# Expert outputs weighted at evacuation and added to their tokens' rows in memory; repeated weight pieces not fetched again

### Which function is being tuned?

```python
xn = layernorm(x)                          # x: (2, 8192, 1024) float32
# attention, 16 heads of 64, over the 8192 tokens of a sequence
q, k, v = xn @ Wq + bq, xn @ Wk + bk, xn @ Wv + bv
ctx = softmax(q @ k.T / sqrt(64)) @ v
y = xn + ctx @ Wo + bo
attn = (y - mean(y)) * rsqrt(var(y) + 1e-3) * gamma + beta
# 8 experts, each token goes to the 2 most probable
probs = softmax(xn @ gate_w)
p, idx = top_k(probs, 2);  p = p / sum(p)
gate, up = split(xn @ gate_up_w[e])        # 1024 -> 2 x 2048, per expert e
expert_out[e] = (silu(gate) * up) @ down_w[e]      # 2048 -> 1024
x = x + attn + sum_k(p[k] * expert_out[idx[k]])
```

### What was edited?

A small memory tensor `slot` of 5888 rows holds, for each slot, the number of its token and its weight. It is filled with a row number past the end and a weight of zero, 32 indirect transfers write the chosen tokens' entries, and it is read back once, all during the attention stage. The evacuations of the down product then multiply each row by the weight of its slot. GpSimd issues two indirect transfers for each block that add the 256 rows to the rows of their tokens in the output; rows whose number is past the end are skipped. The add of a block waits for the evacuations of that block and for the add of the block before; a buffer half of `yst` is written again only when its add has landed. They are issued ahead of piece 4 of the block after next. The tensor `y`, its stores, the gathers and the combination of the 16 tiles are gone. A block whose expert is that of the block before gets row numbers past the end for its weight pieces: its indirect fetches are still issued as before, 276 in all, but skip every row, so the ring keeps what it holds. (The pieces of block 0 and the first piece of block 1 are always fetched, as they stand in the ring in another order.)

```diff
@@ -130,7 +133,7 @@
     d_wsc = nc.dram_tensor("wsc", [EXPERTS * 128 * NPIECE, 4 * D], BF16, kind="Internal").ap()
     d_xno = nc.dram_tensor("xno", [Q, D], BF16, kind="Internal").ap()
     d_xs = nc.dram_tensor("xs", [NBK * BT, D], BF16, kind="Internal").ap()
-    d_y = nc.dram_tensor("y", [NBK * BT, D], F32, kind="Internal").ap()
+    d_slot = nc.dram_tensor("slot", [NBK * BT, 2], F32, kind="Internal").ap()
     d_out = nc.dram_tensor("out", [Q, D], F32, kind="ExternalOutput").ap()
     with ExitStack() as ctx:
...
@@ -375,34 +380,12 @@
                     out=xtb[:, (b % 3) * DC * BT:(b % 3 + 1) * DC * BT].rearrange("p (c n) -> p c n", c=DC),
                     in_=d_xs[b * BT:(b + 1) * BT, :]).then_inc(d_xb[b % 3], 16)
-            def store_block(b):
-                E.wait_ge(v_y0, b + 1)
-                E.dma_start(out=d_y[b * BT:b * BT + 128, :], in_=yst[:, 0:D]).then_inc(d_yw[0], 16)
-                E.wait_ge(a_y, b + 1)
-                E.dma_start(out=d_y[b * BT + 128:(b + 1) * BT, :], in_=yst[:, D:2 * D]).then_inc(d_yw[1], 16)
-
             for b in range(NBK):
                 if b >= 3:
                     E.wait_ge(t_gu, 8 * (b - 2))
                 load_block(b)
-                if b >= 2:
-                    store_block(b - 2)
-            store_block(NBK - 2)
-            for i in range(2):
-                E.wait_ge(d_ow[i], 16 * TQ // 2)
-            for t in range(2):
-                E.dma_start(out=base[:, t * D:(t + 1) * D], in_=d_out[t * 128:(t + 1) * 128, :]).then_inc(d_ba[t], 16)
-            store_block(NBK - 1)
-            for t in range(2, TQ):
-                E.wait_ge(d_fo[t % 2], 16 * (t // 2))
-                E.dma_start(out=base[:, (t % 2) * D:(t % 2 + 1) * D],
-                            in_=d_out[t * 128:(t + 1) * 128, :]).then_inc(d_ba[t % 2], 16)
             for i in range(2):
...
@@ -441,6 +424,18 @@
                     E.indirect_dma_start(
                         out=d_xs, out_offset=bass.IndirectOffsetOnAxis(ap=idx[:, t:t + 1], axis=0),
                         in_=xo, in_offset=None).then_inc(d_sx[t % 2], 16)
+            E.wait_ge(v_tk, 3)
+            E.dma_start(out=d_slot.rearrange("(p n) o -> p (n o)", p=128), in_=slots[:]).then_inc(d_si, 16)
+            E.wait_ge(d_si, 16)
+            for t in range(TQ):
+                for k, idx in enumerate((idxa, idxb)):
+                    E.indirect_dma_start(
+                        out=d_slot, out_offset=bass.IndirectOffsetOnAxis(ap=idx[:, t:t + 1], axis=0),
+                        in_=chosen[:, k, t, :], in_offset=None).then_inc(d_sw, 16)
+            E.wait_ge(d_sw, 16 * 2 * TQ)
+            E.dma_start(out=slots3, in_=d_slot.rearrange("(b p) o -> p b o", p=128)).then_inc(d_sl, 16)
...
+            last_row = E.to_reg(EXPERTS * 128 * NPIECE - 1)
...
             def load_piece(i):
                 b, pc = pieces[i]
                 if i >= NRING:
                     ob, op = pieces[i - NRING]
@@ -481,8 +478,8 @@
                 sl = i % NRING
                 E.indirect_dma_start(
                     out=ring[:, sl * 4 * D:(sl + 1) * 4 * D], out_offset=None, in_=d_wsc,
-                    in_offset=bass.IndirectOffsetOnAxis(ap=widx[:, b * NPIECE + pc:b * NPIECE + pc + 1], axis=0)
-                ).then_inc(d_w[sl], 16)
+                    in_offset=bass.IndirectOffsetOnAxis(ap=widx[:, b * NPIECE + pc:b * NPIECE + pc + 1], axis=0),
+                    bounds_check=last_row, oob_is_err=False).then_inc(d_w[sl], 16)
...
+            last_token = E.to_reg(Q - 1)
+            def add_block(b):
+                E.wait_ge(v_y0, b + 1)
+                E.wait_ge(a_y, b + 1)
+                for i in range(2):
+                    if b:
+                        E.wait_ge(d_yw[i], 16 * b)
+                for i in range(2):
+                    E.indirect_dma_start(
+                        out=d_out, out_offset=bass.IndirectOffsetOnAxis(ap=slot_row[:, 2 * b + i:2 * b + i + 1], axis=0),
+                        in_=yst[:, i * D:(i + 1) * D], in_offset=None, compute_op=ALU.add,
+                        bounds_check=last_token, oob_is_err=False).then_inc(d_yw[i], 16)
+            E.wait_ge(v_sr, 1)
+            for i in range(2):
+                E.wait_ge(d_ow[i], 16 * TQ // 2)
             for i in range(NRING, len(pieces)):
+                b, pc = pieces[i]
+                if pc == 4 and b >= 2:
+                    add_block(b - 2)
                 load_piece(i)
-            for i in range(2):
-                E.wait_ge(d_yw[i], 16 * NBK)
-            for t in range(TQ):
-                if t >= 2:
-                    E.wait_ge(v_cmb, t - 1)
-                for idx, dst, landed in ((idxa, yga, d_ga), (idxb, ygb, d_gb)):
-                    E.indirect_dma_start(
-                        out=dst[:, (t % 2) * D:(t % 2 + 1) * D], out_offset=None, in_=d_y,
-                        in_offset=bass.IndirectOffsetOnAxis(ap=idx[:, t:t + 1], axis=0)).then_inc(landed[t % 2], 16)
+            add_block(NBK - 2)
+            add_block(NBK - 1)
...
+                    E.wait_ge(d_sl, 16)
                     if b:
                         E.wait_ge(d_yw[1], 16 * b)
-                    E.activation(yst[:, D:D + 512], acc[2], AF.Copy)
-                    E.activation(yst[:, D + 512:2 * D], acc[3], AF.Copy).then_inc(a_y, 1)
-            for t in range(TQ):
-                E.wait_ge(v_cmb, t + 1)
-                E.dma_start(out=d_out[t * 128:(t + 1) * 128, :],
-                            in_=base[:, (t % 2) * D:(t % 2 + 1) * D]).then_inc(d_fo[t % 2], 16)
+                    w = slots3[:, 2 * b + 1, 1:2]
+                    E.activation(yst[:, D:D + 512], acc[2], AF.Copy, scale=w)
+                    E.activation(yst[:, D + 512:2 * D], acc[3], AF.Copy, scale=w).then_inc(a_y, 1)
...
+                E.tensor_copy(ebs[:, 0:1], eb[:, 0:1])
+                E.tensor_tensor(out=same[:, 1:NBK], in0=eb[:, 1:NBK], in1=eb[:, 0:NBK - 1],
+                                op=ALU.is_equal).then_inc(v_ro, 1)
+                n += 1
+                E.wait_ge(v_ro, n)
+                E.scalar_tensor_tensor(out=ebs[:, 1:NBK], in0=same[:, 1:NBK], scalar=PAST_END, in1=eb[:, 1:NBK],
+                                       op0=ALU.mult, op1=ALU.add).then_inc(v_ro, 1)
+                n += 1
+                E.wait_ge(v_ro, n)
                 E.tensor_tensor(out=widx[:].rearrange("p (b s) -> p b s", s=NPIECE),
-                                in0=eb[:].unsqueeze(2).to_broadcast([128, NBK, NPIECE]),
-                                in1=rcon[:, RC_P:RC_I].unsqueeze(1).to_broadcast([128, NBK, NPIECE]), op=ALU.add)
+                                in0=ebs[:].unsqueeze(2).to_broadcast([128, NBK, NPIECE]),
+                                in1=rcon[:, RC_P:RC_I].unsqueeze(1).to_broadcast([128, NBK, NPIECE]),
+                                op=ALU.add).then_inc(v_ro, 1)
+                n += 1
+                E.wait_ge(v_ro, n)
+                E.tensor_add(widx[:, NPIECE:NPIECE + 1], eb[:, 1:2], rcon[:, RC_P:RC_P + 1])
...
-                E.tensor_reduce(wta[:], by_token(prod), AX.X, ALU.add).then_inc(v_ro, 1)
+                E.tensor_reduce(chosen[:, 0, :, 1], by_token(prod), AX.X, ALU.add).then_inc(v_ro, 1)
                 n += 1
                 E.wait_ge(v_ro, n)
                 E.tensor_sub(prod[:], routw[:], prod[:]).then_inc(v_ro, 1)
                 n += 1
                 E.wait_ge(v_ro, n)
-                E.tensor_reduce(wtb[:], by_token(prod), AX.X, ALU.add).then_inc(v_ro, 1)
+                E.tensor_reduce(chosen[:, 1, :, 1], by_token(prod), AX.X, ALU.add).then_inc(v_ro, 1)
...
+            E.wait_ge(d_sl, 16)
+            E.tensor_copy(slot_row[:], slots3[:, :, 0]).then_inc(v_sr, 1)
...
+                    E.wait_ge(d_sl, 16)
                     if b:
                         E.wait_ge(d_yw[0], 16 * b)
-                    E.tensor_copy(yst[:, 0:512], acc[0])
-                    E.tensor_copy(yst[:, 512:D], acc[1]).then_inc(v_y0, 1)
-            for t in range(TQ):
-                sl = slice((t % 2) * D, (t % 2 + 1) * D)
-                E.wait_ge(d_ba[t % 2], 16 * (t // 2 + 1))
-                E.wait_ge(d_ga[t % 2], 16 * (t // 2 + 1))
-                E.scalar_tensor_tensor(out=base[:, sl], in0=yga[:, sl], scalar=wta[:, t:t + 1], in1=base[:, sl],
-                                       op0=ALU.mult, op1=ALU.add).then_inc(v_c1, 1)
-                E.wait_ge(d_gb[t % 2], 16 * (t // 2 + 1))
-                E.wait_ge(v_c1, t + 1)
-                E.scalar_tensor_tensor(out=base[:, sl], in0=ygb[:, sl], scalar=wtb[:, t:t + 1], in1=base[:, sl],
-                                       op0=ALU.mult, op1=ALU.add).then_inc(v_cmb, 1)
+                    w = slots3[:, 2 * b, 1:2]
+                    E.tensor_scalar(out=yst[:, 0:512], in0=acc[0], scalar1=w, scalar2=None, op0=ALU.mult)
+                    E.tensor_scalar(out=yst[:, 512:D], in0=acc[1], scalar1=w, scalar2=None,
```

(42 more changed lines are left out.)

### Where does the old version spend its time?

The page is one execution under the profiler, slowest core; times in us unless marked ns, Lnnn a source line. Parts: engine busy times, 40 slices in busy tenths (PEclk is TensorE's granted clock), DMA queues, the critical chain, the costliest instruction groups (busy, mean ns, idle before and its releaser), DMA issues.

```text
span 3621.3 us, 83297 instructions; the slowest of 8 cores (3526.1 to 3621.3 us)
## 1 busy us (share of the span) xinstructions
PE 3079.7 (85%) x34274; PEld 1876.0 (52%) x34274; DVE 669.3 (18%) x1092; ACT 2219.9 (61%) x2505; POOL 457.5 (13%) x533
## 2 busy tenths in 40 slices
PE   4589988999999999999998887799698697699850
PEld 3345444555555555555554443476466475477630
DVE  5621111111111111111110005611011011011113
ACT  5689888999999999999998994211011010011100
POOL 1003100000000000000001002322122121122212
PEclk9799999999999999999999998899899898899985
DMA  8985899665555555555557002599999999999958
GB/s 245 301 272 176 165 148 155 137 132 139 140 126 140 139 135 141 133 131 139 124 145 200 2 2 105 160 298 286 222 323 253 231 322 224 234 306 329 272 198 275
DMA packets 162458, 688.80 MB, mean 190 GB/s; under 512 B 60944, under 2 KB 61072, under 8 KB 97968
## 3 DMA queue, kind: packets, MB, share of 16 engines
q0 software_dynamic: 73072, 454.33, 47.1%
q1 hardware_dynamic: 86720, 220.75, 25.7%
q10 hardware_dynamic: 2304, 8.39, 0.6%
HBM read 698.21 MB, written 182.98 MB: 243 GB/s over the span
## 4 chain that ended last, share of the span: by engine, by line
PE 69%; DMA 10%; ACT 9%; issue 6%; DVE 4%; another core or an unknown queue 1%; POOL 0%; DVEq 0%; ACTq 0%; SPq 0%; POOLq 0%
PE psB L635 17%; PE psA L617 16%; PE psA L727 16%; ACT pt L796 8%; PE psK L540 6%; PE psV L548 5%; DMA ring<-wsc,widx 5%; PE psB L748 4%; PE psK L748 2%; PE psV L748 2%; DMA out<-base 1%; PE psK L544 1%; PE psB L698 1%; DMA xst<-x 1%
## 5 line engine op out<-in xcount | busy, mean ns | idle before, releaser
L796 ACT ACTIVATE pt<-psA 128x1024 bf16<-128x1024 f32 x2048 | 1900.5, 1058 | 79.3 <-PE psA L617 65.8
L635 PE MATMUL psB<-vx,pt 128*128 128x65 bf16 x16384 | 864.7, 195 | 28.6 <-DVE cx L1081 13.5
L635 PEld LDWEIGHTS psB<-vx,pt 128*128 128x128 bf16 x16384 | 616.4, 98 | 504.9 <-issue 504.8
L617 PE MATMUL psA<-qt,kt 64*128 64x512 bf16 x4096 | 806.5, 388 | 66.6 <-ACT pt L796 59.6
L727 PE MATMUL psA<-xtb,ring 128*128 128x256 bf16 x5888 | 672.2, 278 | 114.8 <-issue 46.5
L727 PEld LDWEIGHTS psA<-xtb,ring 128*128 128x128 bf16 x5888 | 586.6, 100 | 201.4 <-issue 118.5
L840 ACT ACTIVATE silb<-psA 128x512 f32<-128x512 f32 x184 | 109.8, 597 | 655.2 <-PE psA L727 655.2
L617 PEld LDWEIGHTS psA<-qt,kt 64*128 64x128 bf16 x4096 | 206.9, 92 | 432.4 <-issue 348.8
L540 PE MATMUL psK<-xnTs,wqkv 128*128 128x512 bf16 x1024 | 373.7, 398 | 25.0 <-DVE kt L868 9.5
L548 PE MATMUL psV<-wqkv,xnTs 128*128 128x128 bf16 x4096 | 367.3, 220 | 7.3 <-issue 7.2
L482 POOL DMA_INDIRECT ring<-wsc,widx x276 | 259.4, 940 | 886.5 <-PE psA L727 558.7
(11 more groups left out here) (152 smaller groups left out, 1174.7 us busy)
## 6 DMA issues: line engine op xcount, KB each, us to landing
xnTs<-xnT SPq DMA_DIRECT2D x112, 1024.0 KB
wsc<-gate_up POOLq DMA_DIRECT2D x64, 1024.0 KB, 8.9
xst<-x SPq DMA_DIRECT2D x64, 512.0 KB, 11.8
wsc<-down POOLq DMA_DIRECT2D x32, 1024.0 KB, 8.8
y<-yst SPq DMA_DIRECT2D x46, 512.0 KB
xnT<-xnTs SPq DMA_DIRECT2D x16, 1024.0 KB, 9.2
xs<-zero POOLq DMA_DIRECT2D x1, 11776.0 KB, 51.0
xre<-x SPq DMA_DIRECT2D x16, 512.0 KB, 3.4
```

The costliest lines, as they stand in the source:

```text
L617: mm = E.matmul(psA[:, o:o + 512], kt[p % 2][hh * 64:hh * 64 + 64, kc * 128:(kc + 1) * 128], qt_[p % 2][hh * 64:hh * 64 + 64, qb * 512:(qb ...
L635: mm = E.matmul(psB[:, hh * 512 + j * 65:hh * 512 + j * 65 + 65], pt[:, po:po + 128], vx[p % 2][:, vo:vo + 65], start=(kc == 0 and j == 0) ...
L796: E.activation(pt[:, (g % 4) * 1024:(g % 4 + 1) * 1024], psA[:, (g % 2) * 1024:(g % 2 + 1) * 1024], AF.Exp, bias=EXP_BIAS, scale=0.125).th ...
```

### How long did it take before?

| what | value |
|---|---|
| median of 3 runs | 3627.0 us (3613.55 to 3833.41) |
| the profiled execution | 3622.87 us |
| its span on the slowest core, core 6 | 3621.3 us |
| spans of all 8 cores | 3526.1 to 3621.3 us |
| PE, ACT, DVE, POOL busy | 85%, 61%, 18%, 13% |
| memory read, written | 698.21 MB, 182.98 MB |
| chain that ended last | PE 69%, DMA 10%, ACT 9%, issue 6%, DVE 4% |

### What happened to the run time?

New time over old: 0.9305, so faster.

The changed kernel takes 3369.94 us (median), the kernel before 3620.28 us in the same comparison: the ratio is 0.9305, with a 95% interval of 0.925 to 0.936. The forecast was 3310 us with a range of 3260 to 3420 us. One of the four executions of the changed kernel took 3575.04 us, with the cores of one die at a lower granted clock; such executions, which most kernels here have, are left out of the ratios and of the times told of the experiments.

The account below looks back on a forecast made before the run. The prediction took the expert stage to be paced by the tensor engine's 41.76 us cycles once weight waits vanish, with adds hidden. Sum: 3627 - 207 (waits) - 118 (tail) + 8 (hiccups) = 3310 us, range 3260 to 3420 us.

Parts of the forecast that it names:

- The stage at its own rhythm: Expert stage: nearly all 23 cycles at 41.76 us once most blocks skip their weight pieces, 960 us, so minus 207 us.
- The tail: Stretch after the last matmul, 126 us of gather, weighting and storing: disappears, about 8 us left, so minus 118 us.
- The adds stay hidden: Expert stage: each block's accumulating transfer pair takes 15 to 25 us and fits before its buffer's next evacuation.
- some 31 us of room: From a pair's issue to the buffer's next evacuation: about five units of 3.5 us and the down product of 14 us.
- the landing was sized from an empty queue: Adds: a 512 KB gather lands in 7.5 us; an add, reading and writing its target, needs two to three times that.
- the slot table was taken to be off the path: Attention stage: the table adds 34 small transfers, off the path.
- all new hiccups: Whole kernel: an allowance of 8 us added to the forecast time.

### Why was the prediction right, but 60 us too low?

**What made the kernel faster.** Two separate savings, each seen in the slowest core. The expert stage shrank from 1165.6 to 964.7 us, since the tensor engine no longer waits for weight pieces. With the skipping alone added to the kernel before, the stage fell to 967 us and the whole to 3428.83 us, while the tail of 130 us stayed; with the skipping alone taken out of the changed kernel, the whole rose to 3480.9 us. And the stretch behind the last matmul shrank from 128.6 to 13.0 us, as no tiles are combined there any more.

**The stage at its own rhythm.** The prediction took a block at 41.76 us when nothing holds it up, and 23 of them, for a saving of 207 us. It was 200.9 us. The chain of waits steps by 41.76 us to the last block and the granted clock is 1.00 (2.4 GHz) for the whole stage, where the waits had pulled it to a mean of 0.92 between the two levels. An engine busy for 960 of 964 us kept the upper level.

**The tail.** Predicted were 118 us less, measured 115.6. Two evacuations, one pair of issues and the landing are left.

**The adds stay hidden, under a condition.** The prediction gave a pair of adds 15 to 25 us of landing and some 31 us of room. In the changed kernel no evacuation waits for an add. But the landing was sized from an empty queue, and that condition carried the result: with all weight pieces fetched again the chain waited 32 to 43 us at a time for an add, and these waits were 38.6% of it, the largest part. The two halves of the change don't add up as if they were independent. Against 3620.28 us, skipping alone saves 191 us and the adds with all pieces fetched save 139 us, 331 us together; both at once save 250 us (one execution each of the two partial kernels). What they share is the expert stage: it fell from 1165.6 us to 967 us by the one, to 1094.6 us by the other, and to 964.7 us by both.

**The step that failed: the slot table was taken to be off the path.** The prediction called it 34 small transfers during attention, off the path, and allowed 8 us for all new hiccups. The expert stage began 48.6 us later on the slowest core. The reasoning had asked only whether any engine waits for the table; none does. But while GpSimd issues the 32 indirect transfers, the tensor and scalar engines nearly stand still: the third attention block took 106.1 us in place of 67.5 us, 38.6 us more, on the die that was behind the other. The cause was tested. With the 32 transfers done twice the block took 150.3 us. With a second round whose rows are skipped it took 152.8 us, so it is not the writing of the rows. With rows of 64 bytes in place of 8 it took 116.6 us, so on that die it is not the shortness of a row in this range; on the other die the standstill was gone with 64 bytes. Spread out, one behind each 1 MB weight piece, the transfers still cost: attention ended 48 to 77 us later than without a table and the kernel took 3382.96 to 3413.38 us, so it is not the burst alone. The rest of the 60 us is smaller: 6 us in the stage, 2 us in the tail, and some 15 us by which the profiled execution was faster than the median.

**By what way the transfers hold the engines up is not shown.** Between matmuls of one accumulation, with no wait in the program between them, lie 1.2 to 2.6 us in which the trace names nothing that they wait for. The Trainium skill, in "Runtime: NRT & Kernel Launch", section "Instruction fetch mechanics", says that each engine's sequencer drives its own DMA queue and fetches the next 16 KiB of instructions through it while it works; the packets of about 0.02 MB in the queue named "instruction" agree with that. Only one of them arrived in 46 us. But a lack of instructions does not follow: from 402 to 454 us none arrived, and yet the tensor engine started 129 matmuls in the last 14 us of it.

The Trainium skill, in "DMA: Bandwidth & Descriptors", section "Specifications", says that transfers under 512 bytes are done as read-modify-write. The runs neither confirm nor exclude that for the rows of 8 and of 64 bytes, as both lie under it, and skipped rows still left 992 short packets. It isn't needed for such a standstill, though: 12 weight pieces of 1 MB, with rows of 8 KB, issued back to back late in attention, left the scalar engine busy for 5.81 of 16 us on the die that was behind, and for 14.98 of 15 us on the other. The kernel before shows the same.

**What stays open.** The price of one such transfer here is about 1.2 us of everybody's time (38.6 us for 32), about the pace of 1.23 us at which they are issued. Yet the weight fetches of the expert stage, of which some 187 MB or 15 blocks' worth are skipped (454.33 less 266.88 MB), cost nothing visible beside its matmuls at 3.5 us apart. The 32 scatters of rows of 2 KB, issued in pairs about 6 us apart, can have cost no more than the 4 to 8 us by which the attention blocks beside them are longer on the die that is behind (64 to 68 us in the kernel before, against 60). Neither was a wider spacing of the small transfers tried away from the weight pieces, nor a slot table made with fewer of them. Why one die suffers more than the other isn't known.

### What carries over to other kernels?

Price a change that removes a stall by the rhythm of the undisturbed stretches of the same stage: here 23 times 41.76 us was right to 1%. Ask of every indirect transfer not only who waits for it but what goes on beside its issue: 32 transfers of 1 KB each cost 39 us of a stage that needed none of their data. Look in the trace of the kernel before for a burst of the same kind and at what the other engines do in it; here the 12 weight pieces issued back to back would have told. Compare a core only with one that is on the same side of the two dies. And when two parts of a change use one queue, judge the room of the second with and without the first.

### What was not expected of the hardware?

- 32 indirect transfers of 128 rows of 8 bytes, issued 1.23 us apart, nearly stopped the tensor and scalar engines (3.84 and 2.05 of 38 us busy) on one of the two dies, at a traffic of 1 GB/s, and lengthened the attention block by 38.6 us. On the other die they left the tensor engine busy for 13.31 to 20.08 of 28 us.
- An indirect transfer whose rows are all but one past the bound costs the other engines as much as one that writes: 85 us more in the block for the two rounds together, against 83 us for two rounds of real writes. GpSimd spends 972 ns on its issue in place of 958 ns.
- An accumulating indirect transfer takes GpSimd 1594 ns to issue (a plain one 958 ns); with the queue full of weight pieces the chain waited 32 to 43 us at a time for those of a block, 512 KB each, to land.
- A skipped fetch of a 1 MB piece is short: in the expert stage, where 15 of 23 blocks skip, the median from issue to landing over 264 fetches is 2.2 us, with a maximum of 17.6 us. GpSimd spends 988 ns on its issue in place of 939 ns.
